# Feed-forward part of an SSM layer: seven block products of 2x2 tiles in place of eight, with sums and differences on VectorE

**Trace summary.** One profiled execution on the slowest core, in us unless ns is written; L12 is line 12 of the kernel. 1 busy time (PEld: TensorE's weight loads), 2 busy tenths in 40 slices (PEclk: granted clock), 3 DMA queues, 4 the chain that ended last, 5 costly groups with the idle time before them and its releaser, 6 DMA issues.

```text
span 1774.4 us, 21005 instructions; the slowest of 8 cores (1766.3 to 1774.4 us)
## 1 busy us (share of the span) xinstructions
PE 1671.7 (94%) x7872; PEld 785.0 (44%) x8008; DVE 403.5 (23%) x736; ACT 257.2 (14%) x418; POOL 222.8 (13%) x422
## 2 busy tenths in 40 slices
PE   4799989899999999999999999999999999999991
PEld 2466634334444444444444444444444444444440
DVE  5351352655511111111011004311111111011006
ACT  2343101323201010010010002001010100110000
POOL 0010000001111111111111111111111111111100
PEclk8899999999999999999999999999999999999996
DMA  8454141214444444444444445544444444444422
GB/s 198 107 86 78 30 72 25 60 36 143 143 153 150 150 153 154 154 154 151 149 151 155 154 155 187 205 154 150 150 152 154 154 154 152 150 151 153 154 84 95
DMA packets 71873, 237.77 MB, mean 134 GB/s; under 512 B 7632, under 2 KB 14160, under 8 KB 71776
## 3 DMA queue, kind: packets, MB, share of 16 engines
q0 software_dynamic: 60080, 218.72, 38.6%
q1 hardware_dynamic: 10832, 17.30, 3.2%
q10 hardware_dynamic: 864, 0.39, 0.1%
HBM read 144.70 MB, written 8.39 MB: 86 GB/s over the span
## 4 chain that ended last, share of the span: by engine, by line
PE 91%; DMA 3%; issue 2%; DVE 2%; ACT 1%; DVEq 0%; SPq 0%; ACTq 0%; POOLq 0%
PE pb L932 50%; PE pb L967 25%; PE pb L888 6%; PE pb L793 5%; PE pb L832 3%; DMA XT<-xT 2%; DMA RING<-w_in_t 1%; PE pb L781 1%; DVE XT L638 1%; PE pb L818 0%; PE pb L849 0%; DVE T L629 0%; PE pb L861 0%; DVE XP L606 0%; PE pb L859 0%
## 5 line engine op out<-in xcount | busy, mean ns | idle before, releaser
L932 PE MATMUL pb<-XN,RING 128*128 128x512 bf16 x4015 | 881.8, 379 | 4.9 <-ACT GS L443 0.6
L932 PEld LDWEIGHTS pb<-XN,RING 128*128 128x128 bf16 x4096 | 400.6, 98 | 484.7 <-issue 2.7
L967 PE MATMUL pb<-FUS,RING 128*128 128x512 bf16 x2007 | 440.2, 379 | 2.2
L967 PEld LDWEIGHTS pb<-FUS,RING 128*128 128x128 bf16 x2048 | 200.4, 98 | 241.6
L691 DVE SCALAR_TENSOR_TENSOR FUS<-pb,COLS,GS 128x512 bf16<-128x512 f32 x128 | 96.1, 751 | 717.1 <-PE pb L932 691.4
L282 POOL DMA_DIRECT2D RING<-wgu_t x256 | 135.7, 531 | 819.5 <-PE pb L932 696.0
L443 ACT ACTIVATE GS<-pb,COLS 128x512 f32<-128x512 f32 x128 | 88.1, 688 | 751.7 <-PE pb L932 748.2
L282 POOL DMA_DIRECT2D RING<-wd_t x128 | 67.8, 530 | 374.2 <-PE pb L967 327.4
L793 PE MATMUL pb<-XN,RING 128*128 128x360 bf16 (+1 forms) x624 | 98.3, 321 | 9.5 <-DMA RING<-w_in_t 7.4
L708 DVE TENSOR_TENSOR YS<-YS,XN 128x512 f32<-128x512 f32 x30 | 20.8, 692 | 370.5 <-ACT XN L449 370.5
L793 PEld LDWEIGHTS pb<-XN,RING 128*128 128x128 bf16 x624 | 61.8, 99 | 45.4 <-issue 10.6
(11 more groups left out here) (80 smaller groups left out, 504.5 us busy)
## 6 DMA issues: line engine op xcount, KB each, us to landing
RING<-wgu_t POOLq DMA_DIRECT2D x256, 512.0 KB, 3.4
RING<-wd_t POOLq DMA_DIRECT2D x128, 512.0 KB, 3.4
RING<-w_in_t POOLq DMA_DIRECT2D x16, 512.0 KB, 14.1
out_xT<-XT SPq DMA_DIRECT2D x16, 512.0 KB, 2.9
XT<-xT SPq DMA_DIRECT2D x8, 720.0 KB, 18.4
RING<-w_out_t POOLq DMA_DIRECT2D x10, 512.0 KB, 5.1
WX<-w_out_t POOLq DMA_DIRECT2D x6, 512.0 KB, 14.0
XT<-xT SPq DMA_DIRECT2D x4, 608.0 KB, 13.0
```

What stands on the lines that cost most here:

```text
L932: m = e.matmul(pb[b][:, 0:512], RT(n)[:, j * 128:(j + 1) * 128], YW(w, j), start=j == 0, stop=j == DT - 1)
L967: m = e.matmul(p[:, 0:512], RT(n)[:, kk * 128:(kk + 1) * 128], FUSE(k), start=k == 0, stop=k == IT - 1)
```

**Timings so far.**

- time, median of 3 runs: 1773.95 us (1772.77 to 1776.07)
- profiled execution: its time; its span: 1775.95 us; 1774.4 us
- TensorE busy in the span: 1671.7 us (94%), 7872 matmuls
- VectorE, ScalarE busy: 403.5 us (23%), 257.2 us (14%)
- from 430 to 1100 us: TensorE, VectorE, ScalarE busy: 665.65, 108.06, 79.98 us
- the same stretch: granted TensorE clock; DMA share; bytes moved: 1.00; 0.44; 152 GB/s
- mean granted clock over the cores: 0.981 to 0.983

**Computes.**

```python
# x: (4, 2048, 2048); ln = layernorm without weights
x = x + ln(attn(ln(x)))    # attn: in-projection, a state scan of 16 states, out-projection, + its input
h = ln(x)                                        # FFN, inner size 8192
gate = silu((h @ w_gate.int8) * s_gate)          # 2048 -> 8192
up = (h @ w_up.int8) * s_up
y = ((gate * up) @ w_down.int8) * s_down         # 8192 -> 2048
x = x + ln(y)
```

**Change tried.** The product W x B with 2x2 blocks of W (128x128 tiles, in "quads") and of B (the two token halves by pairs of input tiles) is made with seven block products. VectorE makes five sums or differences of the bf16 weight blocks for each unit of work (GSUM), and five differences of the activations (XF once; FUS for each quad of inner features). Four quadrants of results are put together from PSUM and copies of it by five additions on VectorE; ScalarE makes three copies for a unit. A unit is one quad of gate ("g") or up ("u") outputs, 2048 deep, or one quad of down outputs over 8 quads of inner features ("d"), and takes 7 x 8 = 56 matmuls where 64 did it before. There are 80 units. The first 4 of 32 quads of gate and up, and the last quarter of the depth of the down product, keep the plain form, 512 matmuls each. Both halves of the tokens now go together, so weights of units are loaded once. Partial sums of the down product go to DRAM and back (y_part) between quarters. The residual is stored to DRAM (x1_keep), which frees XT for the seven forms of each quad, and is loaded again when the units are done. The norms ahead of the FFN are spread differently between other work, and its first half is made with opposite sign.

```diff
-FFN = 2 * IT + 4 * DT
+NF = 4
+QP = IT // 2
+OP = DT // 2
+CH = 8
+GSEQ = {"2": 0, "1": 1, "5": 2, "7": 3, "6": 4}
+VB, UB, PBK = (0, 1, 2), (3, 4, 5), (6, 7)
+DB = (0, 2, 3, 5)
+PAIR_AT = (20, 22, 23, 25, 26, 28, 29, 31)
...
+def seven_units():
+    units = []
+    for c in range(QP // CH):
+        for q in range(CH * c + (1 if c else NF), CH * c + CH + 1):
+            if q < QP:
+                units += [("g", q, 0), ("u", q, 0)]
+        if c < QP // CH - 1:
+            units += [("d", c, o) for o in range(OP)]
+    return units
...
-    d_wgu = nc.dram_tensor("wgu_t", [IT, 128, 4096], I8, kind="ExternalInput").ap()
-    d_wd = nc.dram_tensor("wd_t", [DT, 2, 128, 4096], I8, kind="ExternalInput").ap()
+    d_wgu = nc.dram_tensor("wgu_q", [QP, 2, 128, 4096], I8, kind="ExternalInput").ap()
+    d_wd = nc.dram_tensor("wd_q", [QP // CH, OP, 128, 4096], I8, kind="ExternalInput").ap()
...
+    d_x1 = nc.dram_tensor("x1_keep", [128, DT * TOUT], F32, kind="Internal").ap()
+    d_y = nc.dram_tensor("y_part", [OP, 128, 2048], F32, kind="Internal").ap()
...
+    def FU(q, f):
+        c0 = ((q % 9) * 7 + f - 1) * 512
+        return FUS[:, c0:c0 + 512]
...
+                e.wait_ge(nrm_add, 16 * w + j0 + 2)
+                e.dma_start(out=x1_dr[:, j0:j0 + 2, 512 * w:512 * w + 512],
+                            in_=x_sb[:, j0:j0 + 2, 512 * w:512 * w + 512]).then_inc(x1_st, 16)
...
+        def part_in(c, o):
+            s = (o + 1) % 2
...
+            e.wait_ge(fuse_vec, 4 * (q - NF + 1))
+            e.dma_start(out=gaps[:, 4 * s:4 * s + 4, 288:800], in_=y_dr[o]).then_inc(y_ld[s], 16)
...
+                e.wait_ge(yadd_vec, 4 * (OP * (c - 1) + o + 1))
+            e.dma_start(out=y_dr[o], in_=gaps[:, 4 * s:4 * s + 4, 288:800]).then_inc(y_st[s], 16)
...
+                part_out(c, o)
+                if c > 0 and o + 2 < OP:
+                    part_in(c, o + 2)
...
+            if i == 4:
+                e.wait_ge(d_mm, NU)
+                for k in range(4):
+                    e.dma_start(out=xr_sb[:, 4 * k:4 * k + 4, :],
+                                in_=x1_dr[:, 4 * k:4 * k + 4, :]).then_inc(xr_in[k], 16)
+            if i >= 4:
+                e.wait_ge(y_act, 2 * (i - 4) + 2)
+            e.dma_start(out=gaps[:, g:g + 2, 288:800], in_=y_half[o][:, :, h, :]).then_inc(ye_ld[i % 4], 16)
...
-    for _ in range(2):
-        for i in range(IT):
-            ring_src += [d_wgu[i][:, 0:2048], d_wgu[i][:, 2048:4096]]
-        for t in range(DT):
-            for q in range(4):
-                ring_src.append(d_wd[t, q // 2, :, (q % 2) * 2048:(q % 2 + 1) * 2048])
+    unit_src = [d_wgu[q, k] for _ in range(2) for q in range(NF) for k in range(2)]
+    unit_src += [d_wd[x, o] if kind == "d" else d_wgu[x, kind == "u"] for kind, x, o in SU]
+    unit_src += [d_wd[QP // CH - 1, o] for _ in range(2) for o in range(OP)]
+    for src in unit_src:
+        ring_src += [src[:, 0:2048], src[:, 2048:4096]]
...
+        for k in range(NK - R // 2):
+            if k < K_SU:
+                e.wait_ge(fl_mm, 2 * k + 2)
+            elif k < K_DP:
+                e.wait_ge(c_mm, k - K_SU + 1)
+                e.wait_ge(wsum_vec, 5 * (k - K_SU + 1))
...
+            ring_load(N_FF + 2 * k + R)
+            ring_load(N_FF + 2 * k + R + 1)
...
+            e.copy(out=n2, in_=pb[UB[u % 3]][:, 0:512]).then_inc(n2_act, 1)
+            e.wait_ge(b_mm, u + 1)
+            e.copy(out=s1, in_=pb[PBK[u % 2]][:, 0:512]).then_inc(s1_act, 1)
+            if u > 0 and SU[u - 1][0] == "g":
+                silu(u - 1, 2)
+                silu(u - 1, 1)
+            e.wait_ge(c_mm, u + 1)
+            e.copy(out=n23, in_=pb[UB[u % 3]][:, 0:512]).then_inc(n23_act, 1)
+            if u > 0 and SU[u - 1][0] == "g":
+                silu(u - 1, 0)
+                silu(u - 1, 3)
+
         act_table(e, "natural_log_exp_and_others")
-        for t in range(DT):
-            down(1, t)
-        e.wait_ge(yst_mm, 2)
-        e.wait_ge(nrm_add, 48)
...
+            e.tensor_sub(out=xfm[:, f, p:p + 4, :], in0=a[:, p:p + 4, :],
+                         in1=b[:, p:p + 4, :]).then_inc(xf_vec, 1)
...
+        def weight_sum(u, g):
...
+            if k == 0:
+                ring_wait(e, n)
...
+            if g == "2":
+                op = e.tensor_add(out=dst, in0=a21, in1=a22)
+            elif g == "1":
+                op = e.tensor_add(out=dst, in0=a11, in1=a22)
+            elif g == "5":
+                op = e.tensor_add(out=dst, in0=a11, in1=a12)
+            elif g == "7":
+                op = e.tensor_sub(out=dst, in0=a12, in1=a22)
+            else:
+                op = e.tensor_sub(out=dst, in0=a21, in1=a11)
...
+        def forms(q, r11, r12, r21, r22, done):
+            e.tensor_sub(out=FU(q, 1), in0=r22, in1=r11).then_inc(done, 1)
+            e.tensor_sub(out=FU(q, 3), in0=r12, in1=r22).then_inc(done, 1)
+            e.tensor_sub(out=FU(q, 4), in0=r21, in1=r11).then_inc(done, 1)
+            e.tensor_sub(out=FU(q, 6), in0=r12, in1=r11).then_inc(done, 1)
+            e.tensor_sub(out=FU(q, 7), in0=r21, in1=r22).then_inc(done, 1)
...
+            e.tensor_add(out=dst, in0=pb[VB[u % 3]][:, 0:512], in1=n2).then_inc(c21_vec, 1)
...
+            e.tensor_sub(out=dst, in0=n23, in1=a).then_inc(c12_vec, 1)
...
+            e.tensor_sub(out=dst, in0=pb[VB[u % 3]][:, 0:512], in1=s1).then_inc(c11_vec, 1)
...
+            e.tensor_add(out=dst, in0=pb[UB[u % 3]][:, 0:512], in1=s1).then_inc(c22_vec, 1)
...
+            e.scalar_tensor_tensor(out=dst, in0=src, scalar=SUC[:, col:col + 1], in1=GQ(q, k),
...
+        for u in range(NU + 1):
+            before = SU[u - 1] if u else ("", 0, 0)
+            if u < NU:
+                c21(u)
+            if u + 1 < NU:
+                weight_sum(u + 1, "2")
+                weight_sum(u + 1, "1")
+                weight_sum(u + 1, "5")
+            if before[0] == "u":
+                fuse(u - 1, 2)
+                fuse(u - 1, 1)
+            if before[0] == "d" and before[1] > 0:
+                y_add(u - 1, 2)
+                y_add(u - 1, 1)
+            if u:
+                c11(u - 1)
+                c22(u - 1)
+            if before[0] == "u":
+                fuse(u - 1, 0)
+                fuse(u - 1, 3)
+            if before[0] == "d" and before[1] > 0:
+                y_add(u - 1, 0)
+                y_add(u - 1, 3)
+            if u + 1 < NU:
+                weight_sum(u + 1, "7")
+                weight_sum(u + 1, "6")
+            if u < NU:
+                dsum(u)
+                c12(u)
+            if before[0] == "u" and before[1] < QP - CH:
+                q = before[1]
+                e.wait_ge(fuse_vec, 4 * (q - NF + 1))
+                forms(q, FU(q, 2), BT[q % 2][:, 0:512], BT[q % 2][:, 512:1024], FU(q, 5), form_vec)
...
+        def down_add(i):
+            g = GAP(2 * (i // 2 % 4) + i % 2)
+            e.wait_ge(dp_mm, i + 1)
+            e.wait_ge(ye_ld[i // 2 % 4], 16 * (i // 8 + 1))
+            e.tensor_add(out=g, in0=pb[DB[i % 4]][:, 0:512], in1=g).then_inc(dp_vec, 1)
...
+        for i in range(2 * DT + 1):
+            if i < 2 * DT:
+                down_add(i)
+            if i > 0:
+                y_sums(i - 1)
+            if i == DT + 3:
+                last_var(4)
+            if i in PAIR_AT:
+                last_pair(0, 2 * PAIR_AT.index(i))
...
+        def product(u, bank, g, f, start, stop):
...
+            if g in GSEQ:
+                e.wait_ge(wsum_vec, 5 * u + GSEQ[g] + 1)
+                wt = GSUM[u % 2][:, 1024 * GSEQ[g]:1024 * GSEQ[g] + 1024]
...
+            if u >= 3:
+                e.wait_ge(c11_vec, u - 2)
+                e.wait_ge(c22_vec, u - 2)
+            product(u, VB[u % 3], "4", 4, True, False)
+            product(u, UB[u % 3], "2", 2, True, False).then_inc(a_mm, 1)
+
+        def phase_b(u):
+            if u >= 2:
+                e.wait_ge(s1_act, u - 1)
+            product(u, PBK[u % 2], "1", 1, True, True).then_inc(b_mm, 1)
+
+        def phase_c(u):
+            e.wait_ge(c21_vec, u + 1)
+            product(u, VB[u % 3], "5", 5, False, False)
+            e.wait_ge(n2_act, u + 1)
+            product(u, UB[u % 3], "3", 3, False, False).then_inc(c_mm, 1)
+
+        def phase_d(u):
+            e.wait_ge(d_vec, u + 1)
+            product(u, VB[u % 3], "7", 7, False, True)
+            e.wait_ge(n23_act, u + 1)
+            product(u, UB[u % 3], "6", 6, False, True).then_inc(d_mm, 1)
+
+        for u in range(NU):
+            phase_a(u)
+            phase_b(u)
+            if u:
+                phase_d(u - 1)
+            phase_c(u)
+        phase_d(NU - 1)
...
+                slot = n if k == r else n + 1
+                m = e.matmul(b, QA(slot, r)[:, p * 128:(p + 1) * 128],
+                             FU(q, ((2, 4), (3, 5))[w][k]),
+                             start=q == QP - CH and k == 0, stop=q == QP - 1 and k == 1)
```

(335 more changed lines are left out.)

433 lines of the change are left out of this document (231 added, 202 removed).

**Forecast.** The prediction took TensorE to bound the feed-forward part: 1774 - 139 (matmuls) + 8 (waits in units) + 3 (end of plain quads) + 10 (residual) + 8 (last output tiles) = 1664 us, range 1640 to 1705.

**After the run.** Run time went down by 7.6%.

| | before | after |
|---|---|---|
| undisturbed runs | 1774.9 us | 1637.63, 1637.68, 1637.81, 1648.62 us |
| ratio, 95% interval | | 0.9244, 0.9205 to 0.9283 |
| TensorE: matmuls in the profile; share busy | 7872; 94% | 7368; 95% |
| VectorE, ScalarE busy | 403.5, 257.2 us | 1012.5, 388.7 us |

The change made the kernel 7.6% faster: the time fell by 137 us, from 1774.9 to 1637.7.

What follows compares the result with a forecast made beforehand.

Steps and rivals of the forecast that it cites:

- Main cause: Feed-forward part: TensorE sets the end, and 640 fewer matmuls of 0.217 us save 139 us.
- VectorE beside it: In the 80 units: VectorE needs 19 us a pair against TensorE's 24.3 and fits, with 8 us of waits in all.
- The stall of 1.6 us in every unit: Rival: handshakes between TensorE, ScalarE and VectorE stall all 80 units, 128 us, giving 1792 us; slower was given 0.05.
- Where the plain quads end: At the end of the plain quads, 3 us of waits were expected.
- The residual's load: Last stage: 8.4 MB of residual go ahead of later partial sums in one queue, so the ninth output tile waits 10 us.
- The tail: Last 12 output tiles: 49.5 us of VectorE work under 41.5 us of matmuls costs 8 us; 41 us after the last matmul stay.

**Why the prediction was right, term by term.**

**Main cause: shown.** The time fell by 137 us because TensorE set the pace of the feed-forward part before and still does, and has 640 fewer matmuls of 0.216 us: 138 us. With an eighth product put back into each unit, and all the new vector work, copies and transfers left in, the stretch of the units grew by 138.2 us, from 969.1 to 1107.3, and the kernel took 1779.96 us, against 1637.7 with seven and 1774.9 before the change. The 139 us forecast for this term were right.

**VectorE beside it: right, with too much caution.** The forecast counted 19 us of vector work for a pair of units against 24.3 us of matmuls, and put down 8 us of waits over the 80 units, above all after stores of partial sums. The single operations came out as estimated (0.685 us for a weight sum, 0.692 for an fp32 addition, 0.745 for a scaled product, 0.417 for a bf16 difference), and inside the units no wait is left: in 960 us of them TensorE was busy for 959.93. In a unit read from the trace, the sums for which TensorE waits were ready 3.5 us, two products, ahead of their use; the forecast had some 3 us. With six products the units would have taken 830.6 us without a wait (3840 x 0.2163) and took 846.0 on core 0, and 10.7 us of the difference are four waits that began with a store of partial sums. So the forecast named the right place for waits, and seven products still cover it. The stall of 1.6 us in every unit, which the forecast named as the strongest way to the other side, was far off: with six products the loss is 0.2 us a unit on core 0. The Trainium skill, "VectorE: DVE Perf Modes", section "The perf-mode tier table (the rule you actually need)", puts bf16 operations on two tensors in SBUF at 2x and fp32 ones at 1x: the trace nearly agrees, 685 against 1225 ns for 1024 columns, 1.8 times.

**Where the plain quads end: right in sum, half of it in another place.** 3 us were forecast for the change from plain quads to units. TensorE waited 1.4 us there, and another 1.8 us, which the forecast did not name, at the end of the last unit, where no other product is left to cover VectorE's sum.

**The residual's load: right in size, wrong in mechanism.** The step that failed said that later partial sums would wait behind the 8.4 MB of the residual in the same queue and so hold up the ninth output tile of the last stage (the plain last quarter of the down product) by 10 us. The partial sums did come late, and VectorE waited 8.8 us for them, but TensorE had four banks to go on with and did not feel it. It waited 5.2 us for weights instead, which another queue brings: the load took 18.6 us, where 3.4 us was the median in the kernel before, while the DMA engines were full. With the residual in four pieces over the stage, the same loads, issued at the same point of the stage, landed in 4.9 us (median) in place of 20.1, TensorE's wait was gone, the stage took 112.4 us in place of 119.1, and the kernel 1631.0 us. The Trainium skill, "DMA: Bandwidth & Descriptors", section "Issuing engines are not separate DMA queues", says that transfers issued by different engines run on the same 16 DMA engines and interleave; the trace agrees, with the 18.6 us of a load in one queue while the burst ran in another.

**The tail: right.** 8 us of vector work left over at the end were forecast, and 41 us after them as before. The matmul of the final sums began 10.1 us after the last matmul of the down product, in place of 1.8 (core 0), so 8.3 us later; from that last matmul to the end of the span the tail grew by 5.8 us, from 41.0 to 46.8.

**What the prediction left out: the norms ahead of the FFN.** It priced their new spread at nothing. In the kernel before, TensorE waited 9.7 us in the out-projection for squares, which ScalarE makes from results of VectorE's normalisation. That part alone, put into the kernel before, gave a ratio of 0.9949, 9.1 us. In the changed kernel the stretch from the start of the out-projection to the start of the FFN is 11.2 us shorter (143.5 us for 154.7).

The sum with the measured terms is 1774.9 - 138.2 (matmuls) - 11.2 (norms) + 3.2 (both ends of the units) + 6.7 (residual) + 5.8 (tail) = 1641.2 us, 3.5 us above the measured 1637.7. The cause of this rest stays open. A candidate is the start of the kernel: with the same code up to there, the out-projection began at 235.6 us (changed kernel), 237.2 (residual in pieces) and 240.0 (eight products), and at 240.7 in the kernel before (each the mean of 8 cores in one execution).

The forecast of 1664 us was too high by 26: 8 us of waits inside the units that did not come, 11 us for the norms, some 5 us for smaller losses from the residual and at the end, and that rest, less 1.5 us by which the time before and the matmul term went the other way. Three of the four runs (1637.6 to 1637.8 us) lie just under the forecast's lower bound of 1640 us. The main term was right to 1 us; the losses beside it were nearly all too large, and they did not offset each other.

**What to carry to other kernels.**

Seven block products in place of eight paid in full here, where TensorE is the limit and the sums stay in the shadow: add up the vector time for each unit from measured rows, and see how far ahead each result that a matmul waits for is ready (here 3.5 us, two products). A large transfer issued at a change of stage took the DMA engines from the weight ring just when the ring was shortest; in four pieces it cost TensorE nothing. Before a change is priced, look for existing waits in the stretches that it merely reorders: a spread of norms was worth 9 us by itself here.

**What was not expected of the hardware.**

VectorE went from 13% busy (126.45 of 950 us) to 68% beside TensorE without any loss at TensorE: a matmul still took 0.2163 us, at a granted clock of 1.00.

The wait of 5.2 us for weights cost more than itself. Windows of core 0 from the end of that wait on (columns as above; the granted clock stands third from the end):

```profile
1495.00:1497.00 2.00, 1.41 (x4) 0.58 (x5) 0.00 (x0) 0.00 (x0) 0.00 (x0) 0.50 0.96 330
1497.00:1499.00 2.00, 2.00 (x8) 0.73 (x6) 0.00 (x0) 0.00 (x0) 0.00 (x0) 0.67 1.09 351
1499.00:1502.00 3.00, 3.00 (x16) 1.36 (x14) 0.77 (x2) 0.00 (x0) 0.00 (x0) 1.00 1.13 397
```

The granted clock, 1.00 (2.4 GHz) before the wait, was 0.50 (1.2 GHz) when TensorE went on, and single matmuls took up to 631 ns in place of 379; by 1502 us it was 1.00 again. Of the 6.7 us that the residual in pieces saved in that stage, 1.5 are not the wait itself.
